# A two-layer graph network: edge-type coefficients made ring by ring in layer 2 instead of in the setup

**Trace summary.** One profiled execution on the slowest core, in us unless ns is written; L12 is line 12 of the kernel. 1 busy time (PEld: TensorE's weight loads), 2 busy tenths in 40 slices (PEclk: granted clock), 3 DMA queues, 4 the chain that ended last, 5 costly groups with the idle time before them and its releaser, 6 DMA issues.

```text
span 790.6 us, 16999 instructions
## 1 busy us (share of the span) xinstructions
PE 626.3 (79%) x5018; PEld 499.7 (63%) x5018; DVE 625.3 (79%) x1881; ACT 250.5 (32%) x630; POOL 573.4 (73%) x593
## 2 busy tenths in 40 slices
PE   3246988979989624988999998888888888888861
PEld 2233778969989422766667666666766666667651
DVE  4999987979796879878878777777877777778456
ACT  0236657757765484111111111111111111111105
POOL 7876877767757905677777777777777777777783
PEclk9555999989999956999999999999999999999965
DMA  8733122222222021111111111111111111111112
GB/s 214 180 97 124 52 80 75 80 75 70 79 58 74 1 67 48 48 53 53 53 53 50 53 53 53 53 52 51 53 53 53 53 52 51 53 53 53 54 24 81
DMA packets 34363, 52.02 MB, mean 66 GB/s; under 512 B 10107, under 2 KB 24034, under 8 KB 34338
## 3 DMA queue, kind: packets, MB, share of 16 engines
q0 software_dynamic: 17792, 36.47, 16.3%
q1 hardware_dynamic: 13180, 11.50, 5.1%
q10 hardware_dynamic: 3366, 3.77, 2.0%
HBM read 46.10 MB, written 5.60 MB: 65 GB/s over the span
## 4 chain that ended last, share of the span: by engine, by line
POOL 24%; DVE 22%; PE 22%; issue 20%; DMA 6%; ACT 3%; DVEq 2%; POOLq 0%; ACTq 0%
POOL keys_room L534 21%; PE misc L896 7%; PE z_ps L798 6%; DMA keys_room<-x_dram,idx 5%; DVE keys_room L1080 5%; PE ring_ps L914 3%; PE z_ps L928 2%; DVE oh_src L1079 2%; DVE sum L1101 2%; PE ring_ps L789 2%; DVE late L1302 2%; DVE Y L1101 1%; DVE stats L1226 1%; POOL late L451 1%; DVE keys_room L1040 1%
## 5 line engine op out<-in xcount | busy, mean ns | idle before, releaser
L534 POOL DMA_INDIRECT keys_room<-x_dram,idx x364 | 345.3, 949 | 135.9 <-issue 127.3
L896 PE MATMUL misc<-Xparts,sum 128*128 128x384 bf16 x1300 | 234.7, 333 | 26.3 <-DVE Xparts L1267 14.1
L896 PEld LDWEIGHTS misc<-Xparts,sum 128*128 128x128 bf16 x1300 | 129.3, 101 | 105.2 <-issue 21.5
L1244 DVE TENSOR_TENSOR sum<-misc,node_id 128x3200 bf16<-128x3200 f32 x54 | 188.1, 3484 | 7.9 <-PE misc L884 7.8
L696 ACT COPY late<-ring_ps 128x384 f32<-128x384 f32 x104 | 49.7, 478 | 360.9 <-PE ring_ps L914 360.9
L798 PE MATMUL z_ps<-room,Xparts 128*128 128x216 bf16 x1200 | 154.9, 262 | 10.1 <-DVE Y L1101 10.1
L914 PE MATMUL ring_ps<-room,keys_room 128*128 128x96 f32 x832 | 125.6, 280 | 40.4 <-DMA keys_room<-x_dram,idx 40.4
L451 POOL DMA_INDIRECT late<-xs_dram,idx x128 | 127.0, 992 | 39.8 <-issue 37.3
L914 PEld LDWEIGHTS ring_ps<-room,keys_room 128*128 128x128 f32 x832 | 112.7, 193 | 57.6 <-DMA keys_room<-x_dram,idx 51.6
L620 ACT CAST room<-ring_ps 128x300 bf16<-128x300 f32 x288 | 114.2, 411 | 51.6 <-PE ring_ps L789 40.4
L798 PEld LDWEIGHTS z_ps<-room,Xparts 128*128 128x128 bf16 x1200 | 114.3, 99 | 21.4 <-DVE Y L1101 11.3
(11 more groups left out here) (184 smaller groups left out, 475.0 us busy)
## 6 DMA issues: line engine op xcount, KB each, us to landing
keys_room<-x_dram,idx POOLq DMA_INDIRECT x364, 2.5
room<-in_edge_type_dram SPq DMA_DIRECT2D x39, 128.0 KB, 2.9
late<-xs_dram,idx POOLq DMA_INDIRECT x128
room<-in_edge_type_dram ACTq DMA_DIRECT2D x12, 128.0 KB, 3.8
x_dram<-Xs SPq DMA_DIRECT2D x6, 256.0 KB
out_dram<-Y SPq DMA_DIRECT2D x24, 64.0 KB
xs_dram<-Xparts SPq DMA_DIRECT2D x1, 1248.0 KB
xs_dram<-Xparts SPq DMA_DIRECT2D x1, 1056.0 KB
```

Of the source, the lines that this page charges most:

```text
L534: g.indirect_dma_start(G[:, q, :], None, x1_dram[:, :], bass.IndirectOffsetOnAxis(ap=idx[:, b, j:j + 1], axis=0)).then_inc(s_g[q], 16)
L896: last = t.matmul(misc[0][:, 0:3 * D], oh_pick[:, n, h, :], Xparts[:, h, :, :].rearrange("p c f -> p (c f)"), start=(h == 0), stop=(h == H ...
L1244: v.tensor_tensor(oh_pick[:, n, :, :], misc[1][:, n * P:(n + 1) * P].unsqueeze(1).to_broadcast([P, HB, P]), node_id[:, :].unsqueeze(2).to_ ...
```

**Starting point.**

- median of 3 runs: 792.48 us (792.28 to 793.44)
- profiled execution: 792.44 us, span 790.6 us
- PE / DVE / ACT / POOL busy: 79% / 79% / 32% / 73%
- mean granted TensorE clock: 0.91
- DMA moved: 52.02 MB

**Computes.**

```python
def layer1(x, src, dst, W, b, gamma, beta):
    # ... self loops added to src and dst, deg = edges per target
    norm = dinv[src] * dinv[dst]
    agg = segment_sum((x @ W)[src] * norm[:, None], dst) + b
    y = relu(agg)
    return gamma * (y - mean(y)) * rsqrt(var(y) + 1e-5) + beta

def layer2(h, src, dst, etype, norm, weight, w_comp, bias):
    coef = w_comp[etype]                     # edges x 8
    msg = sum(h[src] @ weight[b] * coef[:, b][:, None] for b in range(8)) * norm
    return relu(segment_sum(msg, dst) + bias)

x = layernorm(x + layer1(x, src, dst, ...))
x = layernorm(x + layer2(x, src, dst, edge_type_32, edge_weight1, ...))
```

**Modification.** The setup makes no coefficients. For each ring SyncE loads the types of its 16 tiles (four loads of 512 edges, each broadcast to 32 partitions), ScalarE turns them into one-hots in two passes, as relu(1 - |type - id|), and TensorE makes the ring's coefficients with 12 matmuls in PSUM. VectorE multiplies them from there with the edge weights, and makes the ring's `ohw` just ahead, with the 12 window columns innermost. The types of ring 0 are loaded and turned into a one-hot in the setup, ScalarE's part of that standing ahead of layer 1's batches; SyncE issues the load behind the store of layer 1's gather table and the loads of the picks.

```diff
-        ohw = sb("ohw", [P, WIN, TILES], BF16)
+        ohw = sb("ohw", [P, RING, WIN], BF16)
-        coef = sb("coef", [P, TILES, K], F32)
+        types = sb("types", [P, CT * P], I32)
+        apart = sb("apart", [P, CT * P], BF16)
+        oh_type = sb("oh_type", [P, CT * P], BF16)
...
-        coef_ps = [z_ps[0], ring_ps[3]]
-        coef_here = z_ps[1][:, 0:RING * K].rearrange("p (t k) -> p t k", k=K)
+        coef_ps = z_ps[1][:, 0:RING * K]
+        coef_here = z_ps[1][:, RING * K:2 * RING * K].rearrange("p (t k) -> p t k", k=K)
...
-        def load_types(eng, c):
+        def load_types(eng, i):
             for g in range(GROUPS):
-                e0 = (g * GT + c * CT) * P
+                e0 = (i * RING + g * CT) * P
                 n = min(CT * P, E - e0)
-                eng.dma_start(types[g * R:(g + 1) * R, c % TYPE_SLOTS, 0:n],
-                              etype[e0:e0 + n].partition_broadcast(R)).then_inc(s_types[c % TYPE_SLOTS], 16)
+                eng.dma_start(types[g * R:(g + 1) * R, 0:n],
+                              etype[e0:e0 + n].partition_broadcast(R)).then_inc(s_types, 16)
...
 # SyncE, setup
-            for c in range(TYPE_SLOTS, CHUNKS):
-                sp.wait_ge(s_oht, c - TYPE_SLOTS + 1)
-                load_types(sp, c)
...
+            load_types(sp, 0)
+            sp.wait_ge(s_apart, 1)
+            load_types(sp, 1)
...
+            with sp.Fori(0, n_pass) as w:
+                for i in range(2, RINGS + 2):
+                    sp.wait_ge(s_apart, w * RINGS + i)
+                    load_types(sp, i % RINGS)
...
 # GpSimd, setup
-            for c in range(CHUNKS):
-                pool.wait_ge(s_types[c % TYPE_SLOTS], 16 * GROUPS * (c // TYPE_SLOTS + 1))
-                if c >= 2:
-                    pool.wait_ge(s_cmm, c - 1)
-                g.tensor_scalar(oh_type[:, c % 2, :], types[:, c % TYPE_SLOTS, :], rel_id[:, :], None,
-                                ALU.is_equal).then_inc(s_oht, 1)
...
 # ScalarE: the copies w_out of the setup leave; ahead of layer 1:
+            def type_one_hots(n):
+                act.wait_ge(s_types, n * (16 * GROUPS) + 16 * GROUPS)
+                act.wait_ge(s_oht, n + 1)
+                a.activation(apart[:, :], types[:, :], ACT.Abs, bias=rel_id[:, :], scale=-1.0).then_inc(s_apart, 1)
+                act.wait_ge(s_apart, n + 1)
+                act.wait_ge(s_cmm, n + 1)
+                a.activation(oh_type[:, :], apart[:, :], ACT.Relu, bias=ones[:, 0:1], scale=-1.0).then_inc(s_oht, 1)
+            act.wait_ge(s_relid, 1)
+            act.sem_inc(s_oht, 1)
+            type_one_hots(0)
...
 # ScalarE, layer 2
-                coef_of_ring(w, 0)
-                coef_of_ring(w, 1)
+                type_one_hots(w * RINGS + 1)
                 with act.Fori(0, RINGS - 2) as i:
+                    type_one_hots(w * RINGS + i + 2)
                     sums_out(w, i)
-                    coef_of_ring(w, i + 2)
...
 # TensorE: w_of_edges leaves the setup
+            def coefs(n):
+                pe.wait_ge(s_oht, n + 2)
+                for j in range(CT):
+                    for k in range(3):
+                        last = t.matmul(coef_ps[:, j * GROUPS * K:(j + 1) * GROUPS * K],
+                                        oh_type[:, j * P:(j + 1) * P], wparts[:, k, :], start=(k == 0), stop=(k == 2))
+                last.then_inc(s_cmm, 1)
...
+                pe.wait_ge(s_add, w * STEPS + 1)
+                coefs(w * RINGS)
...
+                pe.wait_ge(s_S, w * (2 * RINGS) + 4)
+                coefs(w * RINGS + 1)
-                with pe.Fori(0, RINGS - 1) as i:
+                with pe.Fori(0, RINGS - 2) as i:
                     tiles_of(w, i, whole, beside=True)
+                    pe.wait_ge(s_S, (w * RINGS + i) * 2 + 6)
+                    coefs(w * RINGS + i + 2)
                     through_bases(w, i, i, whole, 0)
...
 # VectorE
-                v.tensor_tensor(ohw[:, :, :], rel[:, :].unsqueeze(1).to_broadcast([P, WIN, TILES]),
-                                iota_win[:, :].unsqueeze(2).to_broadcast([P, WIN, TILES]),
-                                ALU.is_equal).then_inc(s_ohw, 1)
...
                 v.tensor_tensor(
                     S[:, b * HALF:(b + 1) * HALF, :, :],
-                    ohw[:, :, bass.ds(t0, HALF)].rearrange("p j t -> p t j").unsqueeze(2)
-                    .to_broadcast([P, HALF, K, WIN]),
+                    ohw[:, b * HALF:(b + 1) * HALF, :].unsqueeze(2).to_broadcast([P, HALF, K, WIN]),
                     coef_here[:, b * HALF:(b + 1) * HALF, :].unsqueeze(3).to_broadcast([P, HALF, K, WIN]),
                     ALU.mult).then_inc(s_S, 1)
             def weigh(w, i):
-                dve.wait_ge(s_here, w * RINGS + i + 1)
-                v.tensor_tensor(coef_here, coef_here,
-                                ew[:, bass.ds(i * RING, RING)].unsqueeze(2).to_broadcast([P, RING, K]),
-                                ALU.mult).then_inc(s_weighed, 1)
+                dve.wait_ge(s_S, (w * RINGS + i) * 2 + 2)
+                v.tensor_tensor(ohw[:, :, :], relw[:, bass.ds(i * RING, RING)].unsqueeze(2).to_broadcast([P, RING, WIN]),
+                                iota_win[:, :].unsqueeze(1).to_broadcast([P, RING, WIN]),
+                                ALU.is_equal).then_inc(s_ohw, 1)
+                dve.wait_ge(s_cmm, w * RINGS + i + 2)
+                some = [P, CT, GROUPS, K]
+                v.tensor_tensor(coef_here.rearrange("p (g j) k -> p j g k", g=GROUPS),
+                                coef_ps.rearrange("p (j g k) -> p j g k", j=CT, g=GROUPS),
+                                ew[:, bass.ds(i * RING, RING)].rearrange("p (g j) -> p j g", g=GROUPS)
+                                .unsqueeze(3).to_broadcast(some), ALU.mult).then_inc(s_weighed, 1)
```

More of the change, by code:

```diff
@@ L68, in gnn_kernel @@
     GROUPS = P // R
[L69 to L74, removed]
+    CT = RING // GROUPS
     X1_PARTS = 6
@@ L82, in gnn_kernel @@
     assert NB * SPAN == TILES and NB % 2 == 0
-    assert GT % CT == 0 and CW <= 512 and TLAST == 32 and 0 < REST
+    assert GROUPS * CT == RING and TLAST == 32 and 0 < REST
     with ExitStack() as ctx:
@@ L180, in gnn_kernel @@
         is_node, at = inside(sum0, 0, BF16, WIN, TG, P)
-        room = sb("room", [P, max((TYPE_SLOTS + 2) * CT * P, BATCH * WIN * HB)], F32)
-        types, at = inside(room, 0, I32, TYPE_SLOTS, CT * P)
-        oh_type, at = inside(room, at, BF16, 2, CT * P)
+        room = sb("room", [P, BATCH * WIN * HB], F32)
         counts, at = inside(room, 0, BF16, 2, HB, BW)
@@ L232, in gnn_kernel @@
         s_lw = sem("s_lw")
-        s_types = [sem(f"s_types{i}") for i in range(TYPE_SLOTS)]
+        s_types = sem("s_types")
+        s_apart = sem("s_apart")
         s_dve = sem("s_dve")
@@ L243, in gnn_kernel @@
         s_cmm = sem("s_cmm")
-        s_cev = sem("s_cev")
         s_deg = sem("s_deg")
@@ L272, in gnn_kernel @@
         s_ohw = sem("s_ohw")
+        s_relw = sem("s_relw")
         s_relid = sem("s_relid")
@@ L275, in gnn_kernel @@
         s_weighed = sem("s_weighed")
-        s_here = sem("s_here")
         s_byb = sem("s_byb")
@@ L386, in _ @@
             sp.dma_start(x1_dram[(HB - 1) * P:N, :], Xs[0:NTAIL, HB - 1, :]).then_inc(s_x1st, 16)
+            n_pass = passes(sp)
+            with sp.Fori(0, n_pass) as w:
+                for i in range(2, RINGS + 2):
+                    sp.wait_ge(s_apart, w * RINGS + i)
+                    load_types(sp, i % RINGS)
+            sp.wait_ge(s_types, n_pass * (RINGS * 16 * GROUPS) + 2 * 16 * GROUPS)
             for h in range(HB):
@@ L400, in _ @@
             g.memset(ew_t[:, TG - 1, :], 0.0).then_inc(s_pad, 1)
-            g.memset(types[:, :, :], 0).then_inc(s_pad, 1)
+            g.memset(types[:, :], 0).then_inc(s_pad, 1)
             g.memset(X[:, HB - 1, :], 0.0).then_inc(s_pad, 1)
@@ L427, in _ @@
                     pool.wait_ge(s_wparts, 2 * k + 2)
-            pool.wait_ge(s_relid, 1)
-            for c in range(CHUNKS):
-                pool.wait_ge(s_types[c % TYPE_SLOTS], 16 * GROUPS * (c // TYPE_SLOTS + 1))
-                if c >= 2:
-                    pool.wait_ge(s_cmm, c - 1)
-                g.tensor_scalar(oh_type[:, c % 2, :], types[:, c % TYPE_SLOTS, :], rel_id[:, :], None,
-                                ALU.is_equal).then_inc(s_oht, 1)
             n_pass = passes(pool)
@@ L518, in _ @@
             pool.sem_inc(s_turn)
-            g.tensor_copy(relw[:, :], rel[:, :])
+            g.tensor_copy(relw[:, :], rel[:, :]).then_inc(s_relw, 1)
             g.tensor_copy(base_row[:, :], base_row0[:, :])
@@ L541, in _ @@
                 pool.sem_inc(s_turn)
-                for j in range(WIN):
-                    last = g.tensor_scalar(ohw[:, j, :], relw[:, :], float(j), None, ALU.is_equal)
-                last.then_inc(s_ohw, 1)
+                pool.sem_inc(s_relw, 1)
                 pool.wait_ge(s_add, (w + 1) * STEPS + 1)
@@ L556, in _ @@
             act.wait_ge(s_pad, 3)
```

(39 more changed lines are left out.)

**Predicted.** Layer 2 was taken as paced by GpSimd's gathers, with the gain from the setup and layer 1's start, where VectorE is nearly always busy: -3.3 - 3 + 2 + 1 = about -3 us, 789.5 us, range 783 to 797 us.

**Outcome.** The kernel now needs 1.6% less time.

The changed kernel takes 780.42 us (778.77 to 780.83, 4 runs) against 792.65 us before (792.28 to 793.44, 4 runs): a ratio of 0.984, 95% interval 0.9823 to 0.9858, or 12.2 us less. The forecast was 789.5 us with a range of 783 to 797.

The account below looks back on a forecast made before the run.

Parts of the forecast that it names:

- 1.3 + about 2 = 3.3 us: Setup and start of layer 1: time saved once GpSimd loses its 13 comparisons, 3.3 us in all.
- The first term: Setup: VectorE's wait for ScalarE's late cast goes away, 1.3 us.
- The second term: Setup: VectorE's operations stretched beside GpSimd get shorter, about 2 us; the pair cited took 4.35 against 3.58 us.
- worth up to 3 us: Start of layer 1: the 5.34 us one-hot of all tiles on VectorE leaves the first batches, gain up to 3 us.
- The late types: Start of layer 1: ScalarE stands before ring 0's types, first batch 5 to 6 us later, about 2 us lost after slack.
- the load landing near 79 us: Ring 0's type load, queued behind the 2.3 MB store of layer 1's table, arrives near 79 us.
- each ring to keep its length: Layer 2: GpSimd's gathers set the pace, 17.4 us per ring; the added work fits into waits and idle time.
- about 1 us ahead of the first: Layer 2: about 1 us more ahead of the first ring.
- a forecast of 0.4: Layer 2, TensorE: a ring's twelve new small matmuls take about 0.4 us and fit its wait of about 2.1 us.

**Why the prediction was wrong: the setup's gain was taken from two rows.**

The direction was right, the size was not: forecast 3 us less, measured 12.2 us less, below the low end of 783 us.

**Main cause.** The edge types were compared on GpSimd in the setup, 13 operations with 45.3 us busy. While they ran, operations of VectorE were held up, and VectorE is the chain of the setup. In the changed kernel VectorE reaches layer 1 at 55.29 us instead of 68.49. With only these comparisons put back into the changed kernel, reading zeros and used by nothing, the time went from 780.42 to 792.43 us, 12.0 us more. They ran back to back there, not with pauses as before, so this is not exactly their former price. With only the comparisons cut to 32 columns in the kernel before, it fell by 10.0 us, from 792.76 to 782.77 us, though all loads, matmuls and evictions stayed.

**The step that failed** is the sum for the setup: "1.3 + about 2 = 3.3 us". VectorE's lead at the end of the setup was 13.2 us. The first term, VectorE's wait for ScalarE's late cast, was right: 1.3 us, and it is gone. The second term, the operations of VectorE "stretched beside GpSimd", had the right mechanism and the wrong size: their longer durations add up to about 10.1 us. It was priced from one pair of operations, 4.35 against 3.58 us. The 48 small one-hots of the histogram alone took 11.88 us beside the comparisons and 7.89 us without. A third term of 1.7 us was missing: GpSimd cleared a smaller room for the types (0.53 against 2.66 us) before VectorE could start.

The reader of the page before could see the stretch. VectorE was busy nearly all of 20 to 60 us, which says that it was the chain, but not that its lengths were its own. Two conversions of one shape (416 columns) stood there at 0.38 and 1.08 us, and after the change both took 0.38 us. Which operations were held varied: one pair of 1,664 columns took 3.56 us beside comparisons, its length without them, while in that stretch four comparisons took 17.95 us instead of the 2.93 us each that they took back to back.

The Trainium skill, page "SBUF — State Buffer", section "Who interferes with whom", says that VectorE and GpSimd share one pair of SBUF ports as an exclusive lock, which VectorE needs for its two-port modes (fast forms that read one operand through both ports) and for a second SBUF operand. The trace agrees that the two engines hold each other up: VectorE's 48 one-hots took 4.0 us more beside the comparisons, with no change to them. The section also has the lock held for the whole instruction. Here no operation of VectorE was held for the length of a comparison, and the measurement decides: the median of the 48 was 240 ns beside them and 249 ns without, and the longest 1102 ns, beside comparisons of 2.9 us. The 10.1 us over 13 comparisons are, as an estimate, 0.8 us for each.

**The one-hot of all tiles, "worth up to 3 us".** The size was near, the reason was not VectorE's time, so the nearness is in part luck. Put back into the changed kernel it cost 1.9 us (782.28 us), while a reduction of the same 5.34 us in its place cost 0.65 us (781.07 us); both are near the scatter of the runs, and the trace decides between them. The one-hot holds a gather on GpSimd for 4.97 us instead of 0.95, the reduction holds none, and layer 1 runs at the pace of its gathers, 128 of them between 70.0 and 240.5 us. With the types loaded early it cost 4.6 us (779.22 against 774.64 us). The same section of the Trainium skill's page holds that a reduction never contends with GpSimd and that two SBUF operands contend with GpSimd's reads; both agree with these runs. It also infers that such a two-operand operation does not stop the making of descriptors. Here the indirect gather, which reads its indices from SBUF, was held, and the measurement decides.

**The late types, "about 2 us" lost.** The step was seen, and undersized: with the types of the first ring loaded behind the edge lists the changed kernel took 774.64 us, so they cost 5.8 us. Forecast was a start of the first batch 5 to 6 us later, with slack to hide all but 2 us of it. Measured, ScalarE's evictions of layer 1 stood 8.9 us later than with the types early (69.05 against 60.20 us), the first gather 3.1 us and the last 6.0 us. So there was slack of about 3 us, not of 4 us out of 6. The forecast also had the load landing near 79 us; the types were there at 67.0 us, since the stores ahead of the load moved up with VectorE.

**The rings.** Forecast was "each ring to keep its length", with about 1 us ahead of the first: right within a microsecond. From first to last gather layer 2 took 457.2 us against 456.4 us; between the last gather of layer 1 and the first of layer 2 there were 48.5 us against 48.6, so the extra microsecond, if it is there, lies behind the first gather. The new 12 matmuls took 0.45 us a ring against a forecast of 0.4, and TensorE's wait for gathered rows fell from 12.2 to 10.2 us per 100 us. That the coefficient products on VectorE fell from 1447 to 953 ns with the window columns innermost was not foreseen; no run here isolates it, and the gathers, which set the pace, did not move.

**The sum again**, as a path from kernel to kernel. 792.76 us before; 782.77 with the comparisons cut short (-10.0); 779.22 with the rest of the change, but the types loaded early and the one-hot of all tiles put back (-3.6); 774.64 without that one-hot (-4.6); 780.42 with the types late (+5.8). Forecast were -3.3 for the first two together, with +1 for the rings, then -3 and +2. Another order gives the one-hot and the late types other shares, since each hides part of the other. The errors went both ways: the setup gave about 10 us more than forecast and the one-hot 1.6 us, and the late types took 3.8 us more.

**Not the clock.** TensorE's granted share of 2.4 GHz in 20 to 60 us was 0.50 before, its lower level of 1.2 GHz, and 1.00 after. With the one-hot of all tiles put back into the changed kernel it was 0.54 in the same stretch, and VectorE reached the end of the setup at the same time as after the change (last pair at 51.74 against 51.78 us). The fastest kernel, with the types early, also had 0.54 there. So a granted share near the lower level did not lengthen this setup.

**What to carry to other kernels.**

Before an operation of GpSimd is called off the path, look for VectorE's operations of one shape that run longer beside it than elsewhere in the trace, and sum all of them: here 45 us of comparisons, off the path by themselves, cost 10 to 12 us of the end. An engine that is busy all the time in a stage may well be its chain, but its durations can contain waits for another engine. Where gathers are issued from GpSimd and set a layer's pace, keep long two-operand operations of VectorE out of it, and put a load that a later stage needs ahead of a large store, not behind it, if an engine that takes its instructions in order will stand before it.

**What the runs showed of the hardware that was not expected.**

- Comparisons on GpSimd (128x1024, int32 to bf16) took 2.93 us each back to back (38.14 us for 13), and 3.50 us on average in the kernel before, where four took 17.95 us. A group of 12 operations of VectorE (128x512, f16 to bf16) took 5.88 us beside them and 2.51 us without.
- The hold did not spread over VectorE's operations. Of 48 of one shape the median was 240 ns beside comparisons, and the longest 1102 ns against 254 ns without them.
- One indirect gather took 4.97 to 5.87 us beside a two-operand one-hot of 5.34 us on VectorE, in each of four kernels that had it, and no gather of layer 1 took more than 1.27 us in the four that had none, one of them with the reduction of 5.34 us in its place.
- The cost of the held gather was 1.9 us or 4.6 us by whether ScalarE's evictions started late or early, and the last gather of the layer came 2.5 us or 4.8 us later: the price of one delay depended on another.
